# Weights loaded by casting DMAs, the low-rank product added inside the ffn sums, and a reordered start and end

## What was changed

- The weights are read by DMAs that cast f32 to bf16 on the way, issued by GpSimd (`ld` steps) straight into their place in SBUF, at most six in flight, the first one after the first tile of x has landed; x tiles 2, 3 and 4 and the masks wait for named weight pieces. GpSimd's casts are gone. The small matrices come in the same way.
- The order of the weights is Wq, Wk, Wf, Wv, Wo. Q is streamed for blocks 0 and 1, K, F and V for block 0; K of block 1 and half of F of block 1 stand between the streamed pieces.
- The 1024x1024 low-rank matrix and its addition to the ffn weight are gone. `lora_down @ down_aux` is computed once and put beside Wg1, so that `t1` gives both the gate's 64 columns and the 4 low-rank columns (`D4`); `U4` holds the other factor. Each pair of F units begins with 4 matmuls of 32 rows (`low_rank`), 8 for a block.
- x is normalised one block ahead. `G`, the ffn output, has two buffers; F of block 6 stands in the last block as filler, and the last `y` is done in halves. In the last chunk the residual is added by VectorE, not by GpSimd. ScalarE loads its table at the start (`WARM`). `T1` is written in two halves from the same 64 rows, since the other 64 rows of `t1` now hold the low-rank columns.

```diff
@@ -79,10 +79,11 @@
 def block_steps(b, fill):
 
     g, h, t = 2 * b, 2 * b + 1, 2 * b + 4
...
-    after_f = fill.index(("F", b, 3))
-    at[-1] += [("t1", b), ("s", g, 0)]
+    after_f = fill.index(("F", b, 3)) if ("F", b, 3) in fill else 0
+    at[-1] += ([("t1", b)] if b >= 2 else []) + [("s", g, 0)]
     at[0] += [("s", g, 1), ("kt", g)]
     if b == 1:
         at[1] += [("nt", 1)]
...
     at[2] += [("qkv", g), ("sv", g), ("kvm", g), ("ost", g), ("kvd", g + 1)]
     if b == 1:
         at[2] += [("y", 1)]
-    at[4] += [("qh", h)]
+        at[4] += [("xst", 6), ("xst", 7)]
+        at[5] += [("xn", 6), ("xn", 7)]
     at[5] += [("no", g)]
     at[after_o] += [("nt", g), ("s", h, 0)]
     at[after_o + 1] += [("s", h, 1), ("kt", h), ("y", g)]
     at[after_o + 2] += [("qkv", h), ("sv", h), ("kvm", h), ("ost", h), ("kvd", h + 1)]
+    last = min(max(after_o + 5, 13), n - 3)
     if t < NTILE:
-        at[5] += [("xst", t)]
-        at[6] += [("xn", t), ("xst", t + 1)]
-        at[8] += [("xn", t + 1)]
         at[max(after_f + 1, 9)] += [("xt", t)]
         at[max(after_f + 2, 12)] += [("xt", t + 1)]
-    last = max(after_o + 5, 13)
-    at[last] += [("no", h), ("qh", g + 2)]
-    at[last + 1] += [("nt", h)]
-    at[last + 3] += [("y", h)]
+    at[last] += [("no", h)]
+    if t + 2 < NTILE:
+        at[last] += [("xst", t + 2), ("xst", t + 3)]
+        at[last + 1] += [("xn", t + 2), ("xn", t + 3)]
+    at[last + 1] += [("nt", h), ("qh", g + 2), ("qh", h + 2)]
+    at[min(last + 3, n - 1)] += [("y", h)]
     s = list(at[-1])
     for i, u in enumerate(fill):
         s.append(u)
@@ -122,38 +124,48 @@
 
 def make_steps():
 
-    s = [("xst", 0), ("xst", 1), ("xn", 0), ("xt", 0), ("xst", 2), ("xn", 1), ("xt", 1), ("xst", 3),
-         ("xn", 2), ("xn", 3)]
-
-    s += [("st", WQ, 0, 0), ("st", WQ, 1, 0), ("xt", 2), ("st", WQ, 2, 0), ("st", WQ, 3, 0),
-          ("xt", 3), ("st", WQ, 4, 0), ("st", WQ, 0, 1), ("st", WQ, 1, 1), ("st", WQ, 5, 0),
-          ("st", WQ, 2, 1), ("st", WQ, 3, 1), ("st", WQ, 6, 0), ("st", WQ, 4, 1), ("st", WQ, 5, 1),
-          ("st", WQ, 7, 0), ("st", WQ, 6, 1), ("st", WQ, 7, 1)]
-    for w, b in ((WK, 0), (WK, 1), (WV, 0)):
-        s += [("st", w, k, b) for k in range(8)]
-
-    s += [("small",), ("lp", 0), ("lp", 1), ("t1", 0), ("qh", 0), ("kvd", 0), ("s", 0, 0),
-          ("V", 1, 0), ("lm", 0), ("lm", 1), ("s", 0, 1), ("kt", 0), ("V", 1, 1), ("gd", 0, 0),
-          ("qkv", 0), ("sv", 0), ("kvm", 0), ("ost", 0), ("kvd", 1), ("qh", 1), ("wf", 0, 0),
-          ("wf", 0, 1), ("V", 1, 2), ("gd", 0, 1), ("wf", 1, 0), ("wf", 1, 1), ("V", 1, 3),
-          ("s", 1, 0), ("no", 0), ("wf", 2, 0), ("wf", 2, 1), ("wf", 3, 0), ("wf", 3, 1), ("s", 1, 1),
-          ("kt", 1), ("wf", 4, 0), ("wf", 4, 1), ("nt", 0), ("qkv", 1), ("sv", 1), ("kvm", 1),
-          ("ost", 1), ("kvd", 2), ("qh", 2), ("wf", 5, 0), ("wf", 5, 1), ("y", 0), ("wf", 6, 0),
-          ("wf", 6, 1), ("wf", 7, 0), ("wf", 7, 1), ("xst", 4), ("no", 1), ("xn", 4), ("F", 0, 0),
-          ("xst", 5), ("F", 0, 1), ("xn", 5), ("F", 0, 2), ("F", 0, 3), ("xt", 4), ("xt", 5)]
-    s += [("cast", WO, k) for k in range(8)]
-    s += block_steps(1, four("Q", 2) + four("K", 2) + four("O", 0) + four("F", 1) + four("V", 2))
-    for b in range(2, NB - 1):
+    s = [("ld", WQ, 0), ("ld", WQ, 1), ("xst", 0), ("ld", WQ, 2), ("xst", 1), ("xn", 0), ("xt", 0),
+         ("ld", WQ, 3), ("xn", 1), ("xt", 1)]
+
+    s += [("st", WQ, 0, 0), ("st", WQ, 1, 0), ("xst", 2), ("ld", WQ, 4), ("xn", 2),
+          ("st", WQ, 2, 0), ("xst", 3), ("ld", WQ, 5), ("xt", 2), ("st", WQ, 3, 0), ("xn", 3),
+          ("st", WQ, 4, 0), ("xt", 3), ("ld", WQ, 6), ("ld", WQ, 7), ("small",)]
+    s += [("ld", w, k) for w in (WK, WF, WV) for k in range(8)]
+    s += [("st", WQ, 5, 0), ("st", WQ, 0, 1), ("st", WQ, 1, 1), ("st", WQ, 2, 1), ("st", WQ, 6, 0),
+          ("st", WQ, 3, 1), ("st", WQ, 4, 1), ("st", WQ, 7, 0), ("st", WQ, 5, 1), ("st", WQ, 6, 1),
+          ("st", WQ, 7, 1)]
+
+    s += [("st", WK, 0, 0), ("st", WK, 1, 0), ("lp",), ("st", WK, 2, 0), ("lu", 0), ("lu", 1),
+          ("st", WK, 3, 0), ("t1", 0), ("st", WK, 4, 0), ("t1", 1), ("st", WK, 5, 0), ("gd", 0, 0),
+          ("st", WK, 6, 0), ("gd", 0, 1), ("st", WK, 7, 0)]
+
+    for u in range(4):
+        s += [("K", 1, u), ("st", WF, 2 * u, 0), ("st", WF, 2 * u + 1, 0)]
+    for u in range(2):
+        s += [("F", 1, u)] + [("st", WV, 4 * u + k, 0) for k in range(4)]
+    s += [("ld", WO, k) for k in range(6)] + [("qh", 0), ("kvd", 0), ("qh", 1), ("ld", WO, 6),
+                                              ("ld", WO, 7)]
+
+    s += [("s", 0, 0), ("V", 1, 0), ("s", 0, 1), ("kt", 0), ("V", 1, 1), ("qkv", 0),
+          ("sv", 0), ("kvm", 0), ("ost", 0), ("kvd", 1), ("V", 1, 2), ("s", 1, 0), ("F", 1, 2),
+          ("xst", 4), ("xst", 5), ("V", 1, 3), ("s", 1, 1), ("kt", 1), ("F", 1, 3), ("no", 0),
+          ("xn", 4), ("xn", 5), ("nt", 0), ("xt", 4), ("qkv", 1), ("sv", 1), ("kvm", 1), ("ost", 1),
+          ("kvd", 2), ("qh", 2), ("qh", 3), ("xt", 5), ("y", 0), ("no", 1)]
+    s += block_steps(1, four("Q", 2) + four("K", 2) + four("O", 0) + four("V", 2))
+    for b in range(2, NB - 2):
         s += block_steps(b, four("O", b - 1) + four("F", b) + four("Q", b + 1) + four("K", b + 1)
                          + four("V", b + 1))
+    b = NB - 2
+    s += block_steps(b, four("O", b - 1) + four("Q", b + 1) + four("K", b + 1) + four("V", b + 1))
 
     b = NB - 1
     g, h = 2 * b, 2 * b + 1
-    s += [("t1", b), ("s", g, 0), ("O", b - 1, 0), ("s", g, 1), ("kt", g), ("qkv", g), ("gd", b, 0),
-          ("O", b - 1, 1), ("gd", b, 1), ("sv", g), ("kvm", g), ("qh", h), ("ost", g), ("s", h, 0),
-          ("O", b - 1, 2), ("s", h, 1), ("O", b - 1, 3), ("no", g), ("F", b, 0), ("qkv", h),
-          ("sv", h), ("ost", h), ("nt", g), ("F", b, 1), ("F", b, 2), ("y", g), ("no", h),
-          ("F", b, 3), ("nt", h), ("OL", 0, 0), ("OL", 0, 1), ("y", h), ("OL", 1, 0), ("OL", 1, 1)]
+    s += [("t1", b), ("s", g, 0), ("F", b - 1, 0), ("s", g, 1), ("kt", g), ("F", b - 1, 1),
+          ("gd", b, 0), ("qkv", g), ("sv", g), ("kvm", g), ("ost", g), ("F", b - 1, 2), ("gd", b, 1),
+          ("s", h, 0), ("F", b - 1, 3), ("s", h, 1), ("O", b - 1, 0), ("no", g), ("O", b - 1, 1),
+          ("qkv", h), ("sv", h), ("ost", h), ("O", b - 1, 2), ("nt", g), ("O", b - 1, 3), ("F", b, 0),
+          ("y", g), ("no", h), ("F", b, 1), ("F", b, 2), ("nt", h), ("F", b, 3), ("y", h),
+          ("OL", 0, 0), ("OL", 0, 1), ("OL", 1, 0), ("OL", 1, 1)]
     return s
...
@@ -216,7 +228,10 @@
     LAMKB = mk("LAMKB", [128, 1024], BF16)
     LAMCB = mk("LAMCB", [128, 512], BF16)
     IDB = mk("IDB", [128, 128], BF16)
-    T1 = mk("T1", [128, 256], BF16)
+    WARM = mk("WARM", [128, 1], BF16)
+    T1 = [mk(f"T1{i}", [128, 256], BF16) for i in range(2)]
+    D4 = [mk(f"D4{i}", [128, 256], BF16) for i in range(2)]
+    U4 = mk("U4", [128, 1024], BF16)
...
@@ -228,20 +243,12 @@
     VEX = [mk(f"VEX{i}", [128, 1], F32) for i in range(2)]
     VEO = [mk(f"VEO{i}", [128, 1], F32) for i in range(2)]
     EXPO = mk("EXPO", [128, 1], F32)
-    LUPB = mk("LUPB", [4, 50], BF16)
-    LDB = mk("LDB", [100, 4], BF16)
-    LUPL = mk("LUPL", [4, 50], F32)
-    LDL = mk("LDL", [100, 4], F32)
+    LUPB = mk("LUPB", [50, 64], BF16)
+    LDB = mk("LDB", [100, 64], BF16)
     assert cur <= 229344, f"sbuf over budget: {cur}"
 
-    WG1L = mk("WG1L", [128, 512], F32, at=off["TH"])
-    WG2L = mk("WG2L", [128, 512], F32, at=off["TH"] + 2048)
-    DAUXL = mk("DAUXL", [100, 1024], F32, at=off["SG0"])
-    UAUXL = mk("UAUXL", [50, 1024], F32, at=off["TH"] + 4096)
-    DAUXB = mk("DAUXB", [100, 1024], BF16, at=off["YT"])
-    LPB = mk("LPB", [4, 1024], BF16, at=off["YT"] + 2048)
-    UAUXB = mk("UAUXB", [50, 1024], BF16, at=off["G"])
-    LMB = mk("LMB", [50, 1024], BF16, at=off["G"] + 2048)
+    DAUXB = mk("DAUXB", [100, 1024], BF16, at=off["SAB"])
+    UAUXB = mk("UAUXB", [50, 1024], BF16, at=off["SAB"] + 2048)
 
 
...
@@ -292,14 +300,12 @@
     s_un = sem("o_affine")
     s_y = sem("y_ready")
     s_res = sem("residual_added")
+    s_fin = sem("last_residual_added")
 
     STEPS = make_steps()
 
 
-    LOADS = [("x", t) for t in range(4)]
-    LOADS += [("w", w, k) for w in (WQ, WK, WV, WF) for k in range(8)]
-    LOADS += [("x", 4), ("x", 5)]
-    LOADS += [("w", WO, k) for k in range(8)]
+    LOADS = [("x", t) for t in range(6)]
...
-
-    CASTS = [(w, k) for w in (WQ, WK, WV, WO) for k in range(8)]
-
-    def cast_done(w, k):
-        return s_cast, CASTS.index((w, k)) + 1
+        return EMPTIED.get((kind, b, u)) or EMPTIED[("st", kind, b, u)]
+
+
+    WLOADS = [(w, k) for w in (WQ, WK, WF, WV, WO) for k in range(8)]
...
+
+                if e[1] in (2, 3, 4):
+                    sp.wait_ge(s_w[{2: (WQ, 0), 3: (WQ, 2), 4: (WV, 6)}[e[1]]], 16)
                 src = dx[e[1] * 128:(e[1] + 1) * 128, :]
-            elif e[0] == "r":
+            else:
```

(200 more changed lines are left out.)

97 lines of the change are left out of this document (53 added, 44 removed).

## The program it belongs to

```python
xn = _layernorm(x, axis=-1)                      # x: (8, 2048, 1024), one sequence per core
# attention half, on xn
q, k, v = silu(xn @ Wq), silu(xn @ Wk), silu(xn @ Wv)          # 16 heads of 64
def step(kv, xs):                                # chunks of 128 tokens, state kv (64 x 64 per head)
    qi, ki, vi = xs
    scores = jnp.einsum('bhid,bhjd->bhij', qi, ki) * mask
    o = jnp.einsum('bhij,bhjd->bhid', scores, vi)
    o = o + lam_q[:, :, None] * jnp.einsum('bhid,bhde->bhie', qi, kv)
    kv = lam_c[:, None, None] * kv + jnp.einsum('bhid,bhie->bhde', ki * lam_k[:, :, None], vi)
    return (kv, o)
o = (o - mu) * jax.lax.rsqrt(var + EPS) * gamma + beta         # over all 1024 features
gate = jax.nn.sigmoid(xn @ Wg1 @ Wg2)                          # Wg1: (1024, 64), Wg2: (64, 1024)
s = o * gate @ Wo
# ffn half, on xn
lilora_weight = up_aux @ (lora_up @ (lora_down @ down_aux))    # (1024,50) (50,4) (4,100) (100,1024)
g = _silu(xn @ W.T + b + xn @ lilora_weight.T)                 # W: (1024, 1024)
return x + s * g
```

## The kernel as it stood

| | |
|---|---|
| time, median of 3 runs | 418.69 us (417.6 to 421.42) |
| profiled execution, its own time | 419.44 us |
| span of the profiled core (core 2, the slowest) | 417.8 us |
| spans of the 8 cores | 411.5 to 417.8 us |
| TensorE busy (matmul) | 368.0 us, 88% of the span |
| TensorE weight load | 283.8 us, 68% |
| VectorE, ScalarE, GpSimd busy | 167.2, 182.1, 162.3 us |
| moved by DMA | 49.18 MB, mean 118 GB/s |

### One profiled run, no edit

The page is one execution under the profiler, slowest core; times in us unless marked ns, Lnnn a source line. Parts: engine busy times, 40 slices in busy tenths (PEclk is TensorE's granted clock), DMA queues, the critical chain, the costliest instruction groups (busy, mean ns, idle before and its releaser), DMA issues.

```text
span 417.8 us, 10444 instructions; the slowest of 8 cores (411.5 to 417.8 us)
## 1 busy us (share of the span) xinstructions
PE 368.0 (88%) x3900; PEld 283.8 (68%) x3900; DVE 167.2 (40%) x239; ACT 182.1 (44%) x365; POOL 162.3 (39%) x188
## 2 busy tenths in 40 slices
PE   0399957867999999899998999899989999999874
PEld 0278823336778768785887768785878578867764
DVE  3600002597246436531646144702744153514631
ACT  0313322423562472656164724564274715463360
POOL 1666635416655305440352117140554035211633
PEclk9999996977999999999999999999999999999998
DMA  7999997256851621610143003310230001000202
GB/s 189 322 318 327 317 321 243 102 155 202 251 204 53 170 83 54 202 53 0 52 136 121 0 2 142 115 51 2 76 126 3 0 33 72 3 0 2 102 25 80
DMA packets 15985, 49.18 MB, mean 118 GB/s; under 512 B 1962, under 2 KB 4138, under 8 KB 15936
## 3 DMA queue, kind: packets, MB, share of 16 engines
...
## 4 chain that ended last, share of the span: by engine, by line
PE 59%; DMA 11%; DVE 10%; issue 8%; POOL 5%; ACT 5%; SPq 1%; DVEq 1%; ACTq 0%; POOLq 0%
PE pr L718 32%; PE pr L728 11%; PE pr L609 4%; DMA LDL<-ldownt 4%; DMA RING<-wk 3%; PE po L785 2%; DMA RING<-x 2%; PE pr L740 2%; PE ps L757 2%; POOL QH L862 2%; ACT ON L589 2%; DMA RING<-wq 2%; DVE BSX L423 2%; PE pr L682 1%; DVE SAB L473 1%
## 5 line engine op out<-in xcount | busy, mean ns | idle before, releaser
L881 POOL TENSOR_TENSOR RING<-RING,SG 128x512 f32<-128x512 f32 x28 | 35.8, 1280 | 105.6 <-DVE SG L508 103.3
L718 PE MATMUL pr<-XNT,WF 128*128 128x256 bf16 x512 | 59.3, 277 | 2.7 <-DVE WF L463 2.7
L473 DVE TENSOR_TENSOR SAB<-ps,MASKT 128x1024 bf16<-128x1024 f32 x32 | 39.1, 1223 | 55.8 <-PE ps L757 55.6
L718 PEld LDWEIGHTS pr<-XNT,WF 128*128 128x128 bf16 x512 | 50.1, 99 | 10.7 <-issue 4.2
L718 PE MATMUL pr<-YT,WO 128*128 128x256 bf16 x448 | 53.2, 273 | 0.3 <-DVE YT L496 0.3
L600 ACT ACTIVATE UN<-pr,HALF 128x128 bf16<-128x128 bf16 x128 | 46.4, 474 | 12.6 <-PE pr L609 12.6
L728 PE MATMUL pr<-WV,XNT 128*128 128x512 bf16 x224 | 50.6, 381 | 0.2 <-ACT TH L555 0.2
L718 PEld LDWEIGHTS pr<-YT,WO 128*128 128x128 bf16 x448 | 42.1, 98 | 7.2 <-issue 1.7
L496 DVE SCALAR_TENSOR_TENSOR YT<-TH,UN 128x1024 bf16<-128x1024 f32 x16 | 19.5, 1221 | 67.4 <-ACT UN L600 67.4
L718 PE MATMUL pr<-XNT,WQ 128*128 128x256 bf16 x384 | 45.1, 273 | 0.8 <-ACT XNT L527 0.8
L718 PE MATMUL pr<-XNT,WK 128*128 128x256 bf16 x384 | 44.5, 273 | 0.0
...
## 6 DMA issues: line engine op xcount, KB each, us to landing
...
```

The lines of the kernel that those rows point to most:

```text
L473: dve.tensor_tensor(out=SAB[:, w * 1024:(w + 1) * 1024], in0=PS[:], in1=MASKT[:, w * 1024:(w + 1) * 1024], op=ALU.mult).then_inc(s_mk, 1)
L718: mm = pe.matmul(bank(st)[:, j * 256:(j + 1) * 256], WS[w][:, k * 1024 + oc * 128:k * 1024 + (oc + 1) * 128], src[:, k * 256:(k + 1) * 256 ...
L881: pool.tensor_tensor(out=acc, in0=acc, in1=SG[n % 2][:], op=ALU.add).then_inc(s_res, 1)
```

## Expected

TensorE was taken to bound the middle, DMA at some 325 GB/s the start. Gains of 10.5, 2, 6, 2, 3 and 1, less 3 for seams, are 21.5 us: 418.7 becomes 397, with 388 to 413 holding it 8 times in 10.

## Measured

Slower: a run takes 1.8% more time than it did.

| | time, us | ratio to the kernel before | 95% interval |
|---|---|---|---|
| before | 418.14 | 1 | |
| changed | 425.32 | 1.018 | 1.014 to 1.022 |

The kernel before was timed with a fourth run here, so its median is 418.14 us where the table ahead of the prediction has 418.69.

What follows compares the result with a forecast made beforehand.

Steps and rivals of the forecast that it cites:

- 16.8 MB at 325 GB/s: At the start: Wq, Wk, Wf and Wv take 52 us to read, so the stream ends near 64 us, as before.
- the added products: Under the weight stream: 45.5 us of block products done by its end, five products of 7 before; 10.5 us gained.
- The rival that was named: Weight stream: casting DMA at half rate, Wv ends near 110 us, time about 437 us; slower by over 1%: chance 0.08.
- The waits that were to go: After the stream, stretches 60:70 and 90:100: TensorE's waits for small weights and the ffn addition both go, 6 us gained.
- x normalised a block ahead: In the middle blocks: normalising x ahead gives 1 us.
- Low rank: 16 low-rank sums over 5.4 us go; eight small matmuls per block cost some 3.5 us: a gain of 2.
- The end: Last stretch, norm chain exposed, busy 7.28 of 10 us: fillers, halves and VectorE's residual gain 3 us.
- The first tile: At the start: with the weights held back, the first x tile lands near 7 us instead of 11.7.

## Review

### Why the prediction was wrong

The forecast was 397 us, faster by 21.5; measured were 425.3 us, slower by 7.2 (1.8%).

**The main cause: the weight stream starves at the start, because its loads stand behind waits.** The forecast took 16.8 MB at 325 GB/s, 52 us without a break from 12 us on, and so let the stream end near 64 us. That step failed. Attention, which stands right behind the stream, began at 78.9 to 87.7 us on the eight cores. The casting loads are issued by GpSimd, one after another with its work on x. Loads of Wq from piece 4 on stand behind the statistics of x tile 2, and all of Wk, Wf and Wv behind those of tile 3; and these tiles are issued only after pieces 0 and 2 of Wq have landed. On the slowest core GpSimd idled 10.2 us, Wk was first issued at 34.1 us, and from 20 to 30 us the DMA engines were busy 22%. Issuing x tiles 2 and 3 at once and the Wq loads ahead of them, nothing else, took the kernel from 425.3 to 415.8 us, slightly faster than the one before (ratio 0.995, 0.993 to 0.997, against 1.018). The tiles alone gave 419.3 us, the Wq loads alone 423.5, which is not clear of the changed kernel's own spread. All of this stood in the diff: a condition on a load, read together with the place of the next load in the program of the engine that issues it. The Trainium skill, "DMA: Bandwidth & Descriptors", section "SWDGE vs HWDGE vs iDMA", says that a DMA that casts can be issued only from GpSimd. The trace agrees as far as it goes: all 40 weight loads are issued by GpSimd, and the software queue, which the kernel before does not have, moves 11.06 MB. So casting on the way puts the loads into the program of an engine that also waits for x.

**The clock.** The idle start also costs speed. TensorE's granted clock is 0.66 from 20 to 40 us, and four Wq matmuls that take 0.60 us at full clock take 1.06 there. Once the gap was closed, the clock was 1.00 from 20 to 50 us. Of the 12.4 us by which the first scores came earlier on the slowest core of each (87.7 to 75.4), 8.9 were waits of TensorE and 3.9 the same matmuls running faster (58.8 to 54.9 us), less 0.4 for a later start.

**Even with the loads on time attention begins at 72 to 76 us, and most of that is TensorE's own work.** This is the second step that failed: the forecast set 45.5 us of products beside a stream of 52 us, let the stream decide, and booked the added products as 10.5 us gained. With the start mended the matmuls from the first weight sum (near 15.5 us) to the first scores take 53.8 to 55.5 us, and TensorE waits only 2.2 to 5.3 us in all, 0.4 to 3.3 of them for loads. On the slowest core, 54.9 us: 49.5 for the weight products (45.5 in the forecast; most of the rest is the lower clock before 20 us), and 5.4 for transposes, gate products and low-rank sums, which that part of the forecast put at nothing. Nor was there much room to fill. In the kernel before, TensorE waited 3.7 to 7.3 us between first weight sum and first scores, nearly all of it for the small weights, and the first scores came at 63.5 to 67.8 us; so most of the added 10.5 us of products simply moved them later.

**The stream itself carries more than the four weights.** The sum of 16.8 MB left out x tiles 2 and 3 (1 MB), the small matrices, and the masks (1.15 MB), which use the same DMA engines; and with six loads in flight, five pieces of Wo were under way (issued from 63.2 to 70.4 us) before the last piece of Wv landed at 74.0. What each of these costs was not tried. In the run with the mended start TensorE waits 0.4 to 3.0 us for the last pieces of Wv, so it costs at most that much there.

**The rival that was named, a casting DMA that does not keep its rate, is not what happened.** In full flow (48.6 to 75.3 us) the DMA engines write 162 GB/s for the casting loads, 324 GB/s of f32 read, as much as the 325 of the plain loads before; with the mended start a piece of 512 KB is replaced every 1.61 us, 326 GB/s. The bytes written must not be read as half speed. (At half the rate the forecast's own sum, 12 us and 103 us, would end at 115 us, where it says 110.)

**The waits that were to go: they went, and others came.** 6 us were put down for the waits for the small weights and for the ffn addition. Both are gone, and F of block 0 and half of F of block 1 are indeed done when attention begins. But between the first scores and the gate product of block 2 the kernel before has 9.2 us of waits of TensorE, and the changed one 11.6: 5.9 for the norm of attention (ON), 2.0 for the masked scores, behind masks of which the last landed at 90.4 us, 1.3 for x and 2.4 in smaller ones. That the missing filler products are the reason was not shown: moving the use of chunk 3's norm behind three more units, with no product added, gave 413.5 us against 414.1, which is not resolved. The wait moved from the norm to ScalarE's copy of the low-rank columns. What would close that seam was not found.

**x normalised a block ahead: a gain that no run shows, and a cost beside it.** It was put down as a gain of 1 us. What it is worth alone was not tried. In the changed kernel the statistics of two tiles, two XN and two scaled q stand in one place, and VectorE is slow beside GpSimd there: an XN of 0.81 us takes 2.46, the gated output (YT) 3.13 instead of 1.21, and TensorE waits 2.7 us for it. The stretch from block 2 to block 3 grew from 45.9 to 50.4 us. With only the second scaled q put back into the next block the kernel took 421.5 us instead of 425.3 (ratio 1.008 against 1.018), and the stretch 46.9 us. The Trainium skill, "SBUF — State Buffer", section "Who interferes with whom", says: "A DVE instruction with two SBUF inputs contends with a GpSimd instruction that reads SBUF". YT reads TH and UN, the scaled q reads q and its factors, and the trace agrees: 3.13 us under a scaled q, 1.21 without. In later blocks the XN is again 2.46 us, but YT comes later, clear of the scaled q, and takes 1.23; from block 4 on a block costs no more than the low-rank sums explain.

**Low rank: right.** The small matmuls were put at 3.5 us for eight blocks, 0.44 each; a block in the middle grew from 45.56 to 46.04 us, 0.48. **The end: right in size.** It was put at 3 us; from the gate product of block 6 to the end the changed kernel takes 79.1 us against 83.1, 4.0 less, and TensorE is busy in all of the stretch from 400 to 410 us. Which of its three changes (fillers, halves, VectorE's residual) gave it was not tried. **The first tile: right**, 7.0 us forecast and found.

With both mended, the start of the stream and the place of the second scaled q, the kernel takes 414.1 us, ratio 0.989 (0.986 to 0.992). The places that the runs show for the 17 us from there to the forecast are the later start of attention (72 to 76 us, where the stream was to end at 64) and the waits in blocks 0 to 2; how they share it was not measured.
